# Router transposes one chunk later, routing in fewer vector steps, and the residual added by an identity product from chunk 5 on

**Profile.** One profiled execution on the slowest core, in us unless ns is written; L12 is line 12 of the kernel. 1 busy time (PEld: TensorE's weight loads), 2 busy tenths in 40 slices (PEclk: granted clock), 3 DMA queues, 4 the chain that ended last, 5 costly groups with the idle time before them and its releaser, 6 DMA issues.

```text
span 1406.8 us, 28339 instructions
## 1 busy us (share of the span) xinstructions
PE 1345.9 (96%) x9976; PEld 1323.7 (94%) x9976; DVE 800.8 (57%) x2016; ACT 696.6 (50%) x1539; POOL 432.5 (31%) x406
## 2 busy tenths in 40 slices
PE   8999998999978899889999999999999999999997
PEld 8989998899978899889999999999999999999997
DVE  5578886788867787625435435435435435435432
ACT  4655555888856655424434434434434434434432
POOL 2467675211100776761111111111111111111111
PEclk9999999999999899999999999999999999999999
DMA  8950002000001232443212213202213202210100
GB/s 264 276 124 0 0 0 91 31 0 0 0 11 33 76 94 66 133 103 111 72 23 89 70 25 91 66 13 81 71 22 91 66 15 82 67 21 7 11 10 9
DMA packets 89391, 84.91 MB, mean 60 GB/s; under 512 B 39876, under 2 KB 80256, under 8 KB 89072
## 3 DMA queue, kind: packets, MB, share of 16 engines
q1 hardware_dynamic: 44496, 70.08, 15.8%
q0 software_dynamic: 44544, 13.22, 6.4%
q10 hardware_dynamic: 288, 0.79, 0.2%
HBM read 56.84 MB, written 32.56 MB: 64 GB/s over the span
## 4 chain that ended last, share of the span: by engine, by line
PE 56%; DVE 1%; POOL 1%; issue 1%; DMA 1%; ACT 0%; POOLq 0%; SPq 0%; DVEq 0%; ACTq 0%
PE S L562 7%; PE S L563 7%; PE S L564 7%; PE O L915 6%; PE O L917 6%; PE O L916 6%; PE R L562 6%; PE R L564 6%; PE R L563 6%; POOL xrows L1700 1%; PE X L846 1%; DMA gr<-xrows 1%; DMA xrows<-rows,slot 0%; POOLq L91 0%; PE X L795 0%
## 5 line engine op out<-in xcount | busy, mean ns | idle before, releaser
L1724 POOL DMA_INDIRECT out_h<-ys,tix x69 | 145.8, 2113 | 636.5 <-ACT ys L1166 393.4
L1603 DVE TENSOR_TENSOR hm<-gl,S 128x374 f32<-128x374 f32 (+1 forms) x144 | 78.3, 544 | 328.8 <-ACT gl L1176 328.8
L915 PE MATMUL O<-wohi,mhi 128*124 128x256 f32 (+3 forms) x792 | 224.4, 283 | 0.0
L917 PE MATMUL O<-wohi,mlo 128*124 128x256 f32 (+3 forms) x792 | 222.3, 281 | 0.0
L916 PE MATMUL O<-wolo,mhi 128*124 128x256 f32 (+3 forms) x792 | 222.3, 281 | 0.0
L562 PE MATMUL S<-gxhi,whi 128*128 128x374 f32 (+3 forms) x576 | 192.9, 335 | 7.7 <-DVE gxlo L1551 5.8
L563 PE MATMUL S<-gxlo,whi 128*128 128x374 f32 (+3 forms) x576 | 192.5, 334 | 0.0
L564 PE MATMUL S<-gxhi,wlo 128*128 128x374 f32 (+3 forms) x576 | 192.4, 334 | 0.0
L562 PE MATMUL R<-gxhi,whi 128*128 128x374 f32 (+1 forms) x480 | 160.0, 333 | 0.0
L564 PE MATMUL R<-gxhi,wlo 128*128 128x374 f32 (+1 forms) x480 | 159.9, 333 | 0.0
L563 PE MATMUL R<-gxlo,whi 128*128 128x374 f32 (+1 forms) x480 | 159.8, 333 | 0.0
(11 more groups left out here) (261 smaller groups left out, 3352.2 us busy)
## 6 DMA issues: line engine op xcount, KB each, us to landing
wst<-in_w SPq DMA_DIRECT2D x16, 1368.0 KB, 9.3
wost<-in_wo SPq DMA_DIRECT2D x8, 1280.0 KB
xrows<-wst SPq DMA_DIRECT2D x1, 9275.0 KB, 48.4
pst<-in_patches SPq DMA_DIRECT2D x7, 864.0 KB, 5.8
out_h<-h SPq DMA_DIRECT2D x16, 276.0 KB
gr<-xrows SPq DMA_DIRECT2D x16, 258.8 KB
gr<-xrows SPq DMA_DIRECT2D x24, 128.4 KB
gr<-xrows SPq DMA_DIRECT2D x8, 256.7 KB
```

Source lines behind the costliest of these rows:

```text
L915: nc.tensor.matmul(o, lh, wohi[0:hn, i, :], start=i == 0, stop=False)
L917: ins = nc.tensor.matmul(o, ll, wohi[0:hn, i, :], start=False, stop=i == NH - 1)
L1603: nc.vector.tensor_tensor(hm[i % 2][0:hn, 0:n], gl[i % 2][0:hn, 0:n], banks((S, R)[i % 2], n, hn)[:, 1, :], ALU.mult).then_inc(s["hm_done" ...
L1724: pool.indirect_dma_start(out=out, out_offset=bass.IndirectOffsetOnAxis(tix[j][0:a, t:t + 1], 0), in_=(ys_first if first and j == 1 else y ...
```

**Starting point.**

| what | before |
|---|---|
| median of the runs | 1410.36 us |
| profiled execution, its own time | 1408.61 us |
| span of the profile | 1406.8 us |
| busy: TensorE, VectorE, ScalarE, GpSimd | 96%, 57%, 50%, 31% |
| granted TensorE clock, share of 2.4 GHz: 420 to 440, 440 to 460, 460 to 478.11, 478.11 to 496.68, 496.68 to 513.49, 513.49 to 530.27 us | 0.84, 0.95, 0.81, 0.82, 0.90, 0.91 |
| busy of VectorE from 513.49 to 530.27 us (16.78 us, two chunks) | 14.02 us |
| TensorE, `state_out` of one chunk (504.28 to 506.87 us) | 2.6 us |
| GpSimd, 96 scatters (L1700), from 455.62 to 610.5 us | 1210 ns each, 1.49 us apart |
| TensorE waits at L846 for the third block of gathered rows | 2.1 us, once |

**Reference program.**

```python
x_proj = einsum('bld,nd->bln', x, B_w)
h = A * h + u                                  # scan over the 69 positions
y = einsum('lbn,dn->bld', hs, C_w) + x * D_param
...
raw = softmax(logits)                          # per token, 8 experts
idx1 = argmax(raw); m1 = one_hot(idx1); gate1 = sum(raw * m1)
rest = raw * (1 - m1)
idx2 = argmax(rest); m2 = one_hot(idx2); gate2 = sum(rest * m2)
p1 = cumsum(m1) - m1;                   m1 = m1 * (p1 < C)      # C = 140 slots, per group of 552 tokens
p2 = cumsum(m2) - m2 + sum(m1_before);  m2 = m2 * (p2 < C)
...
out = combine(gelu(x_e @ w0[e]) * (x_e @ w1[e]) @ wo[e])
```

**Modification.** Four things change. The router transpose of a chunk runs one chunk later on TensorE, ahead of `state_out`, and ScalarE takes its result after the state. `choose` works from the unnormalized exponentials in 12 instead of 14 chained steps, three of which no longer wait for the exponential. `count_tokens` accumulates the first choice's counts into the prefix in PSUM, and `place` reads PSUM directly (11 steps instead of 14 with `take_counts`). From chunk 5 on TensorE accumulates h by an fp32 identity product ahead of the other output products, and ScalarE copies the sum back to h in place of VectorE's addition. The streaming products between chunks, 6 and 6 in two places, become 12 in one place from chunk 5 on.

```diff
+        PE_ADDS = 5
-        STEADY_R, STEADY_S = 6, 6
+        STREAM_FILL, STREAM_STEADY = 6, 12
...
-        RT_CHOICES, RT_TAKEN, RT_ALL = 16, 18, 30
+        RT_CHOICES, RT_TAKEN, RT_ALL = 14, 16, 25
...
                     o = tok3(O)[:, t, :]
-                    nc.tensor.matmul(o, shi[u][:, ts], chi[:], start=True, stop=False)
+                    if c >= PE_ADDS:
+                        nc.tensor.matmul(o, idt[0:TT, 0:TT], tiles(h, c)[:, t, :], start=True, stop=False)
+                    nc.tensor.matmul(o, shi[u][:, ts], chi[:], start=c < PE_ADDS, stop=False)
...
-            def router_transpose(c, dst=R, stream=0):
+            def router_transpose(c, dst=R):
...
-                keep_streaming(dst, stream)
...
-            def count_tokens(g, before=before, counts=counts):
+            def count_tokens(g, before=before):
...
-                                     start=False, stop=t == TPG - 2)
+                                     start=False, stop=False)
                 for t in range(TPG):
-                    i = nc.tensor.matmul(counts, ones[:], m16[:, t, 0:E], start=t == 0, stop=t == TPG - 1)
+                    i = nc.tensor.matmul(before[:, :, E:], ones[:], m16[:, t:t + 1, 0:E].to_broadcast([TT, TPG, E]),
+                                         start=False, stop=t == TPG - 1)
...
                         ln_transpose(pe, n + 1)
+                    if live(c, 3):
+                        router_transpose(c - 3, R)
                     state_out(c - 1, 1 - u)
...
-                if live(c, 2):
-                    router_transpose(c - 2, R, STEADY_R if c >= FILLED else 0)
                 pe.wait_ge(s["s_scan"], c + 1)
-                keep_streaming(S, STEADY_S)
+                keep_streaming(S, STREAM_STEADY if c >= FILLED else STREAM_FILL)
...
             gx_transpose(0, 0, True)
+            router_transpose(NCH - 3, R)
             state_out(NCH - 1, 1)
...
+            def copy_out(c):
+                act.wait_ge(s["so_ps"], c + 1)
+                nc.scalar.activation(tiles(h, c), tok3(O), ACT.Copy).then_inc(s["res_added"], 1)
...
                     rows_rstd(c - 2)
-                if live(c, 3):
-                    take_xf(c - 3, 1 - u)
                 if c:
                     state_hi(c, u)
                 if u == 1 and c >= ROUTE - 1:
                     exp_logits((c - ROUTE + 1) // 2)
+                if live(c, 3):
+                    take_xf(c - 3, 1 - u)
...
                     ln_hi(act, n + 1, 1 - u)
+                if c - 1 >= PE_ADDS:
+                    copy_out(c - 1)
...
             def choose(g):
+                k = step(g, 3, V.scalar_tensor_tensor(r8[2][:], r8[0][:], 0.0, revs, ALU.is_equal, ALU.mult))
+                k = step(g, k, V.tensor_reduce(r1[0][:], r8[2][:], AX, ALU.max))
+                k = step(g, k, V.tensor_tensor(m0, r8[2][:], r1[0][:].unsqueeze(2).to_broadcast(full), ALU.is_equal))
                 dve.wait_ge(s["rt_act"], g + 1)
...
-            def take_counts(g, before=before, counts=counts):
+            def place(g, before=before):
...
                 dve.wait_ge(s["rt_pe"], g + 1)
-                k = step(g, RT_CHOICES + 1, V.tensor_scalar(cnt[:, 0, :], counts, float(CAP), None, ALU.min))
-                step(g, k, V.tensor_copy(p16[:], before))
...
-                k = step(g, k, V.tensor_tensor(second, second, cnt[:].to_broadcast(full), ALU.add))
-                k = step(g, k, V.scalar_tensor_tensor(k16[:], p16[:], float(CAP), m16[:], ALU.is_lt, ALU.mult), k - 1)
-                k = step(g, k, V.tensor_tensor(q16[:], p16[:], base[:, one, :].to_broadcast([TT, TPG, 2 * E]), ALU.add), k - 1)
+                k = step(g, k, V.scalar_tensor_tensor(k16[:], before, float(CAP), m16[:], ALU.is_lt, ALU.mult), k - 1)
+                k = step(g, k, V.tensor_tensor(q16[:], before, base[:, one, :].to_broadcast([TT, TPG, 2 * E]), ALU.add), k - 1)
...
                 if live(c, 1):
-                    add_out(c - 1)
+                    if c - 1 < PE_ADDS:
+                        add_out(c - 1)
                     rows_stats(c - 1)
...
             rows_nb(NCH - 2)
-            add_out(NCH - 1)
+            choose(LAST - 2)
             rows_stats(NCH - 1)
-            choose(LAST - 2)
```

More of the change, by code:

```diff
@@ L213, in fusion_kernel @@
         m16 = sbuf(pre, "m16", [TT, TPG, 2 * E], BF16)
-        p16 = sbuf(pre, "p16", [TT, TPG, 2 * E])
         k16 = sbuf(pre, "k16", [TT, TPG, 2 * E])
         q16 = sbuf(pre, "q16", [TT, TPG, 2 * E])
-        cnt = sbuf(pre, "cnt", [TT, 1, E])
         r1 = [sbuf(pre, f"r1{i}", [TT, TPG]) for i in range(3)]
@@ L220, in fusion_kernel @@
         t2 = [sbuf(pre, f"t2{i}", [TT, TPG, 2]) for i in range(4)]
+        room = sbuf(pre, "room", [TT, (TPG * 2 + 1) * E])
         pad = sbuf(pre, "pad", [P, ROWS_PAD])
@@ L356, in fusion_kernel @@
         before = S[0:TT, 640:640 + TPG * 2 * E].rearrange("p (t e) -> p t e", e=2 * E)
-        counts = S[0:TT, 768:768 + E]
         late_logits = X[0:TT, 512:512 + TPC * E].rearrange("p (t e) -> p t e", t=TPC)
         late_before = X[0:TT, 0:TPG * 2 * E].rearrange("p (t e) -> p t e", e=2 * E)
-        late_counts = X[0:TT, 128:128 + E]
-        RT_CHOICES, RT_TAKEN, RT_ALL = 16, 18, 30
+        RT_CHOICES, RT_TAKEN, RT_ALL = 14, 16, 25
         def pair8(a):
@@ L862, in late @@
                     router_transpose(NCH - 2, O)
-                    count_tokens(LAST - 2, late_before, late_counts)
+                    count_tokens(LAST - 2, late_before)
                 elif i == 2:
@@ L871, in late @@
                     pe.wait_ge(s["rt"], (LAST - 2) * RT_ALL + RT_TAKEN)
-                    count_tokens(LAST - 1, late_before, late_counts)
+                    count_tokens(LAST - 1, late_before)
             def expert(e, last, first=False):
@@ L905, in expert @@
                             pe.wait_ge(s["rt"], (LAST - 1) * RT_ALL + RT_TAKEN)
-                            count_tokens(LAST, late_before, late_counts)
+                            count_tokens(LAST, late_before)
                         pe.wait_ge(s["y_sb"], q * ST + (ST, ST - 1, ST + 1)[t])
@@ L1127, in _ @@
             rows_rstd(NCH - 2)
+            copy_out(NCH - 1)
             norm_rows(NCH - 2)
@@ L1415, in choose @@
             def choose(g):
-                dve.wait_ge(s["rt_act"], g + 1)
[L1418 to L1431, removed]
@@ new lines, in choose @@
+                m0, m1 = m16[:, :, 0:E], m16[:, :, E:]
+                revs = rev[:].unsqueeze(1).to_broadcast(full)
+                k = step(g, 3, V.scalar_tensor_tensor(r8[2][:], r8[0][:], 0.0, revs, ALU.is_equal, ALU.mult))
+                k = step(g, k, V.tensor_reduce(r1[0][:], r8[2][:], AX, ALU.max))
+                k = step(g, k, V.tensor_tensor(m0, r8[2][:], r1[0][:].unsqueeze(2).to_broadcast(full), ALU.is_equal))
+                dve.wait_ge(s["rt_act"], g + 1)
+                k = step(g, k, V.tensor_reduce(r1[1][:], r8[1][:], AX, ALU.add))
@@ new lines, in choose @@
+                k = step(g, k, V.reciprocal(top[:, :, 0], r1[1][:]), k - 1)
+                k = step(g, k, V.scalar_tensor_tensor(r8[0][:], m0, 0.0, r8[1][:], ALU.is_equal, ALU.mult))
+                k = step(g, k, V.tensor_reduce(r1[2][:], r8[0][:], AX, ALU.max))
+                k = step(g, k, V.tensor_tensor(top[:, :, 1], r1[2][:], top[:, :, 0], ALU.mult), k - 1)
+                k = step(g, k, V.tensor_tensor(r8[1][:], r8[0][:], r1[2][:].unsqueeze(2).to_broadcast(full), ALU.is_equal))
+                k = step(g, k, V.tensor_tensor(r8[1][:], r8[1][:], revs, ALU.mult))
@@ L1432, in choose @@
+                k = step(g, k, V.tensor_reduce(r1[0][:], r8[1][:], AX, ALU.max))
+                k = step(g, k, V.tensor_tensor(m1, r8[1][:], r1[0][:].unsqueeze(2).to_broadcast(full), ALU.is_equal))
                 assert k == RT_CHOICES + 1
-            def take_counts(g, before=before, counts=counts):
+            def place(g, before=before):
+                one = slice(g, g + 1) if fixed(g) else bass.ds(g, 1)
+                k = RT_CHOICES + 1
                 dve.wait_ge(s["rt_pe"], g + 1)
-                k = step(g, RT_CHOICES + 1, V.tensor_scalar(cnt[:, 0, :], counts, float(CAP), None, ALU.min))
-                step(g, k, V.tensor_copy(p16[:], before))
@@ L1447, in place @@
+                k = step(g, k, V.tensor_tensor(q16[:], before, base[:, one, :].to_broadcast([TT, TPG, 2 * E]), ALU.add), k - 1)
+                assert k == RT_TAKEN + 1
                 k = step(g, k, V.tensor_reduce(t2[0][:], pair8(k16), AX, ALU.add), k - 1)
@@ L1510, in ssm @@
                 if u == 0 and c >= ROUTE:
-                    take_counts((c - ROUTE) // 2)
                     place((c - ROUTE) // 2)
@@ L1572, in late @@
                 elif i == 2:
-                    take_counts(LAST - 2, late_before, late_counts)
-                    place(LAST - 2)
+                    place(LAST - 2, late_before)
                     less_max(LAST - 1)
@@ L1614, in expert @@
```

(6 more changed lines are left out.)

**Predicted.** The end of the state-space stage was taken to bound the gain, with TensorE limiting odd chunks and the wait for the count even ones. Fill -3.5, pairs -4, tail +1.9, late routing -0.8: -6.4 us, 1404 us, range 1396 to 1411.

**Effect.** About level: a run takes 0.2% less time than it did.

The kernel with the change took 1407.21 us against 1409.49 us (medians of 20 runs each): a ratio of 0.998, 95% interval 0.9971 to 0.999. It is faster by 2.3 us, about a third of what was forecast. The profiled execution took 1406.15 us, with a span of 1404.3 us (1406.8 before).

The account below looks back on a forecast made before the run.

Parts of the forecast that it names:

- The fill gives 3.5 us: Start of the state-space stage: 10.2 us of TensorE waits at the router transpose vanish, about 3.5 us kept by chunk 5.
- From chunk 5 to 15 a pair of chunks takes 17.1 us: State-space scans: odd chunk 8.0 us, bound by TensorE, even chunk 9.1; five pairs give 4 us.
- VectorE sets the pace, and the middle pairs are longer for the cold clock: Scans of chunks 5 to 15: VectorE busy 14.0 of 16.8 us a pair; middle pairs colder and longer, 18.0 us.
- The tail costs 1.9 us, the late routing gives 0.8: Stage end: two last outputs and moved transpose cost 1.9 us; shorter routing of the last groups returns 0.8.
- The experts pass the gain on: Behind the state-space stage: TensorE busy almost throughout, so the change is worth what it moves that stage's end, 6.4 us.
- VectorE's relief: State-space loop: VectorE loses two additions of 0.94 us, about 0.6 of choosing, 0.7 of placing: some 3.2 us a pair.
- strongest way to the other side: State-space stage: output product limits both chunks, 18.6 us a pair; 1413 us; chance of over 0.5% slower 0.11.

**Why the gain was forecast, and why most of it was missing.**

The main cause of the measured outcome: moving the router transposes and shortening the routing gain some 13 us, and adding h by the identity product (with ScalarE's copy back) takes 11 of them back. With h added by VectorE and the rest of the change kept, the kernel took 1396.24 us; with the identity product 1407.21; the kernel before 1409.49. With the transposes moved alone it took 1404.05 us. With the identity product and the copy put into the kernel before by themselves it took 1423.47 us.

The forecast was 1404 us, 6.4 us faster; the time came out 2.3 us faster, inside its range of 1396 to 1411. Its terms:

- *The fill gives 3.5 us, because TensorE no longer waits for the router's rows.* This term was mis-sized: the scan of chunk 5 came 0.8 us earlier (1.0 us counted from the scan of chunk 1). TensorE's 10.2 us of waits for those rows from 420 to 470 us did vanish, but VectorE's waits for the high part xhi did not shrink there (4.5 us before, 5.1 after). Ahead of the scan of chunk 3 VectorE had no idle time from 418.80 to 424.20 us (xlo, addition, statistics and a weight split without a gap), and beside it TensorE made the first tile of the output in 1.65 us (422.89 to 424.54 us), against 0.84 at the upper clock.
- *From chunk 5 to 15 a pair of chunks takes 17.1 us, so five pairs give 4 us.* That is what came: 85.38 us between the two scans (90.22 before), 17.1 a pair, 4.84 us gained. The identity product's cost, 1.4 us a chunk in the forecast, is 1.3 us in the trace.
- *VectorE sets the pace, and the middle pairs are longer for the cold clock.* The first half misses for those middle pairs: with the transposes moved and VectorE's work untouched (73.3 us busy in both) the scans are 84.90 us apart, so 5.3 us of the 90.22 were waits and clock of TensorE, not VectorE's busy time. The second half holds: the granted clock of the stretch was 0.88, and 0.94 with the transposes moved.
- *The tail costs 1.9 us, the late routing gives 0.8.* Together, a loss of 1.1 us, they were mis-sized by 1 us: from the scan of chunk 15 to the third block of rows the kernels took 93.14 us before and 93.23 after.
- *The experts pass the gain on, TensorE being busy almost throughout.* This step failed in the profiled execution. 5.56 us of lead stood at the third block of gathered rows (near the forecast 6.4 in part by luck, as the fill gave 2.7 us less and the pairs and the tail 1.9 more); there TensorE paused 3.13 and 1.85 us, ran on at the lower clock, and 2.5 us of lead were left at the end. With the pauses filled by products that only keep TensorE busy, the changed kernel took 1403.12 us, and in its profile the clock stayed up. But the kernel before gained 0.2% by such filling, too (1406.12 us), so the medians leave open how much of the shortfall this explains.

The Trainium skill, "TensorE: Matmul & The Clock Gate", Part 1, says that the throttled state is the default and that activity releases it. The trace agrees: 0.50 was granted from 620 to 625 us, behind the first pause and across the second, and 1.00 from 620 to 630 us with the pauses filled.

What the forecast did not ask is what its parts do one by one. It credited VectorE's relief with 3.2 us a pair (2.8 us less busy time a pair in the trace) and charged TensorE for the identity product in the same sum, without the sum of the change less that product. That sum was there to make: the waits of VectorE for the count on TensorE, 7.6 us from the scan of chunk 5 to that of chunk 15 before, already said that VectorE is not last in every second chunk. In the changed kernel they are 15.8 us; without the identity product 4.2.

The prediction's strongest way to the other side, TensorE as the limit at 18.6 us a pair, did not come, as the pairs took 17.1 us. The same product in the kernel before, where the router transpose still stood between the output and the next state input, does it: 20.4 us a pair (102.06 over five), with TensorE busy 94.22 of the 102.06 us.

What stays open: between the scans of chunks 5 and 15 the profiles show 7.2 of the 11 us that the identity product and the copy cost, and where the remaining 4 arise is not located, as the one profile without the product is of the slowest of four executions. The product and the copy were not run apart; no wait between these scans in the changed kernel is put down to the copy.

**What to carry to other kernels.**

Work moved from a busy engine to one that it waits for in the same loop can lengthen the loop: look in the waits which engine is last at each hand-over, not which is busy over the stage. Where a change has several parts, make the sum without each one; here the kernel without the identity product was 11 us faster than the whole change. Products that only keep TensorE busy can be free: taking 60 of them out left it busy as long here, at a lower granted clock (0.91 against 0.98). A pause can cost something behind it as well: after pauses of 3.13 and 1.85 us the granted clock was still 0.83 from 625 to 630 us.

**What the runs showed of the hardware.**

A product of 256 columns in fp32 takes 0.43 to 0.44 us of TensorE's time at the upper clock (three a chunk lengthen the output's tiles from 0.84 to 1.28 us); a streaming product (one that only keeps TensorE busy) of the same width on rounded fp32 takes 0.13 us (12 in 1.53 us in the chain that ended last). The Trainium skill, "FP8 and Floating Point Precision", section "TensorE Precision Notes", says that true fp32 takes four passes through the array; here the two differ by a factor of 3.4.

Halving the streaming products from 12 to 6 a chunk left TensorE busy for 82.55 us instead of 82.12 between the scans of chunks 5 and 15, because the granted clock fell from 0.98 to 0.91. A pause of 2.04 us at the second expert's start left the clock at 1.00 in the kernel before (665 to 670 us) and was followed by 0.66 in the changed one (660 to 665 us). Runs of one kernel lie 8 us apart (1402.79 to 1411.12 us for the changed kernel) with the mean granted clock of the run: 0.989 in the fastest, 0.982 in the slowest.
